# Transposing a block's aggregated rows two blocks later, with its sums three tiles later, in a graph layer on one core

## The chip, the cores and the metric

The kernel runs on one NeuronCore of a Trainium2 chip. The engines that matter are TensorE (PE, matmuls and transposes; PEld are its weight loads), VectorE (DVE), ScalarE (ACT), GpSimd (POOL, which here issues the indirect DMAs that gather rows) and SyncE (SP, which issues the plain DMAs). Each runs its own list of instructions in order, and they wait for each other by semaphores. The metric is the device time of one launch in microseconds.

## The reference, cut to what matters

12,500 nodes with 256 features, 212,500 edges (`src`, `dst`, sorted by `dst`). Everything is float32.

```python
xn = layernorm(x)
# graph part: mean over the edges into each node
summed = segment_sum(xn[src], dst, N)
agg = summed / max(counts, 1)
g = relu(agg @ W_l.T + b_l + xn @ W_r.T) + xn
# linear attention over all nodes, 8 heads of 32
q, k = elu(xn @ wq + bq) + 1, elu(xn @ wk + bk) + 1
v = xn @ wv + bv
kv, k_sum = einsum('lhd,lhe->hde', k, v), k.sum(rows)
a = (q @ kv) / (q @ k_sum + 1e-6) @ wo + bo
x1 = x + g + a
y = layernorm(x1)
# experts: the mean of y over all nodes picks 2 of 8, both are applied to every node
top2, gates = route(mean(y) @ Wr + br)
out = x1 + layernorm(sum(gate_e * (gelu(y @ W1_e + b1_e) @ W2_e + b2_e)) + y) * gamma + beta
```

## The kernel before

First the rows of x are normalised and stored as a table of two float16 parts each, so that one gather fetches a row (stage 1, to about 106 us). Then come 49 blocks of 256 nodes. The edges of a block are 34 tiles of 128 edges, in 8 batches (`BATCH`: tiles 0, 4, 8, 13, 17, 21, 25 and 30 begin one). For each tile GpSimd issues one indirect DMA (L728) that gathers 128 rows into one of 34 slots of a ring, VectorE makes one-hot matrices of the destinations, and TensorE adds the tile's rows into the block's sums with two matmuls (L1364, L1365). GpSimd may reuse the slots of a batch when TensorE has used them (`batch_used`) and when ScalarE has copied the row numbers of that batch (`indices`, L803), so it can be at most one block ahead.

Between the tiles TensorE does the dense work of the blocks. A number `k` of the tile says when: the tables `DENSE`, `BASE` and `TURN_...` in the code set it. Blocks 0 to 9 carry the keys of the attention (`key_work`), blocks 10 to 19 the dense work of two blocks each (`double_work`), and blocks 20 to 48, the late ones, the dense work of one block each (`dense`, and `dense_last` for 48). In a late block b, before the tile given:

- tiles 1 and 2: the mixed product of b-1 (normalised queries by M, L1190 with M_s), waits for VectorE's `qhat_made`
- tile 6: xn of b is transposed (L1166)
- tile 10: the sums of b-1 are transposed (`turn_sums`, L1245), after VectorE joined the strips and ScalarE scaled them (L843)
- tiles 14 and 15: queries of b (L1174)
- tiles 18 and 19: neighbour product of b-1 (L1190 with mats). It closes the output in PSUM, and its signal is `o_made`
- tiles 26 and 27: normalisers of b (L1183)
- tile 28: y of b-1 is transposed (`turn_y`, L1234), waits for `y_made`
- tiles 32 and 33: base of b (L1201 and what follows), waits for `x1_made` of b-1

Behind `o_made` of b-1 stands this chain: ScalarE's Relu (`rectified`, L868), VectorE's addition to x1 (`middle`, L1671) and its statistics (L1456 to L1486), ScalarE's normalisation to y (`block_y`, L875), TensorE's transposes (L1234) and ScalarE's copy of them into the resident yT with the sum over the block (`block_yT`, L883). Only one buffer holds y and one PSUM bank the transposes; the bank also holds the queries, which wait for `yt_ready`. VectorE normalises the queries (L1688, L1690, L1692) after the statistics of the block. ScalarE's order within a late block is that of `stage3`. The strips that it takes (L836) are the partial sums that TensorE left in two PSUM banks; a batch that begins with tile 13, 21 or 30 overwrites one of them.

All engines run the late blocks by `over_late`: a loop over pairs of blocks, 20 to 45, and then 46 to 48 in straight line. After the blocks the router picks the experts, and stage 5 (from about 2670 us) applies them.

## Time and profile before

| | |
|---|---|
| median of 3 runs | 3235.05 us (3232.57 to 3248.78) |
| profiled execution | 3237.19 us |
| its span | 3235.7 us |
| TensorE busy | 2207.4 us (68%) |
| GpSimd busy | 1658.8 us (51%) |
| VectorE busy | 1379.4 us (43%) |
| ScalarE busy | 946.4 us (29%) |

The shares are averages over stages with different limits. In the profile's 40 slices of 81 us GpSimd is 5 to 6 tenths busy until slice 32, that is through all the blocks, and idle after it; TensorE is 5 to 7 tenths busy until then and 9 in stage 5. The granted clock of TensorE is 6 to 8 tenths through the blocks and 9 or more in stage 5. A wait is put down to the engine whose signal ended it; "remote" means that no instruction of this core was found for it, "issue" that the profile shows nothing that it waited for.

### The profile page before, as it was taken

How to read it: one execution, taken by the hardware profiler on the slowest of the kernel's cores; microseconds unless marked ns; L12 is line 12 of the kernel's file. 1: busy time of each engine (PE TensorE's matmuls, PEld its weight loads, DVE VectorE, ACT ScalarE, POOL GpSimd, SP SyncE). 2: the span in 40 equal slices, each digit the busy share in tenths (PEclk: the TensorE clock that was granted, in tenths of full speed). 3: DMA queues.
4: the chain of work that ended last, by engine and by line, in shares of the span. 5: the costliest groups of instructions: out<-in, count | busy, mean ns of one | idle time of the engine just before them, and what ended most of it. 6: DMA issues, size and time to landing. Idle time of an engine off the chain costs nothing.

```text
span 3235.7 us, 35853 instructions
## 1 busy us (share of the span) xinstructions
PE 2207.4 (68%) x11008; PEld 1640.0 (51%) x11008; DVE 1379.4 (43%) x3095; ACT 946.4 (29%) x2217; POOL 1658.8 (51%) x1903
## 2 busy tenths in 40 slices
PE   6467665767677776555556566455555559999998
PEld 2255554544455554333434344343343448999997
DVE  8223222334444453232423333323243246677777
ACT  6323222212222221111111111111111125655555
POOL 6666666665656566666666666666666620000000
PEclk9788877878878786777768677676776779999999
DMA  9533333233333333333333333333333322222121
GB/s 304 176 109 115 115 114 103 81 99 111 111 108 113 109 115 109 101 105 103 105 105 101 107 100 106 104 100 106 103 105 104 102 72 75 71 65 78 58 78 61
DMA packets 205192, 340.33 MB, mean 105 GB/s; under 512 B 33117, under 2 KB 151130, under 8 KB 205114
## 3 DMA queue, kind: packets, MB, share of 16 engines
q0 software_dynamic: 80160, 219.14, 23.5%
q1 hardware_dynamic: 124538, 119.81, 11.5%
q8 instruction: 43, 0.70, 0.1%
q10 hardware_dynamic: 416, 0.39, 0.1%
q14 instruction: 35, 0.29, 0.0%
HBM read 288.01 MB, written 51.20 MB: 105 GB/s over the span
## 4 chain that ended last, share of the span: by engine, by line
PE 38%; another core or an unknown queue 32%; issue 14%; ACT 7%; DVE 6%; DMA 1%; ACTq 0%; DVEq 0%; POOL 0%; SPq 0%
PE pd L1408 8%; PE pc L1393 4%; PE pa L1393 4%; PE pd L1190 4%; PE pd L1068 3%; PE pd L1201 2%; PE pa L1365 2%; PE pa L1364 2%; PE pc L1078 2%; PE pd L1174 1%; PE pd L1204 1%; PE pd L1205 1%; PE pc L1245 1%; PE pd L1234 1%
## 5 line engine op out<-in xcount | busy, mean ns | idle before, releaser
L728 POOL DMA_INDIRECT ring<-xn_table,idxb x1661 | 1598.9, 963 | 921.1 <-issue 537.1
L1408 PE MATMUL pd<-parts 128*128 128x256 f32 (+1 forms) x1568 | 312.3, 282 | 2.9 <-DVE parts L1877 2.9
L1234 PE MATMUL pd<-ident,work 128*128 128x128 f32 x196 | 44.3, 367 | 359.3 <-ACT work L875 318.8
L1190 PE MATMUL pd<-mats,work 128*128 128x256 f32 x784 | 260.5, 460 | 27.7 <-issue 17.1
L836 ACT ACTIVATE ring<-pa 128x257 f32<-128x257 f32 x196 | 75.2, 384 | 645.9 <-remote 364.3
L1408 PEld LDWEIGHTS pd<-parts 128*128 128x128 f32 (+1 forms) x1568 | 253.1, 188 | 11.9 <-DVE parts L1877 4.0
L1365 PE MATMUL pa<-ring 128*128 128x257 f16 x828 | 238.6, 307 | 29.2 <-issue 29.1
L1364 PE MATMUL pa<-ring 128*128 128x256 f16 x828 | 237.0, 305 | 25.4 <-issue 25.1
L1364 PE MATMUL pa<-ring,ohh 128*128 128x256 f16 x833 | 229.3, 296 | 34.6 <-issue 34.4
L1365 PE MATMUL pa<-ring,ohh 128*128 128x257 f16 x833 | 230.5, 297 | 18.9 <-issue 18.6
L1190 PEld LDWEIGHTS pd<-mats,work 128*128 128x128 f32 x784 | 156.5, 221 | 160.0 <-issue 129.0
L1234 PEld LDWEIGHTS pd<-ident,work 128*128 128x128 f32 x196 | 30.3, 186 | 376.0 <-ACT work L875 333.5
L1408 PE MATMUL pd<-W_lo_t,parts 128*128 128x256 f32 x784 | 219.7, 280 | 0.0
L1201 PE MATMUL pd<-blo_b,ones 1*128 1x512 f32 x196 | 151.9, 862 | 80.7 <-DVE work L1671 52.0
L1671 DVE TENSOR_TENSOR work<-work,pd 128x512 f32<-128x512 f32 x49 | 33.6, 686 | 386.0 <-ACT work L868 244.1
L1647 DVE TENSOR_TENSOR ring<-ring 64x514 f32<-64x514 f32 x49 | 33.6, 686 | 362.9 <-ACT ring L836 309.6
L1078 PE MATMUL pc<-yT 128*128 128x257 f32 x392 | 116.6, 449 | 76.1 <-DVE yT L1504 44.7
L1690 DVE RECIPROCAL work<-work 128x512 f32<-128x512 f32 x49 | 164.3, 3353 | 1.7
L1496 DVE TENSOR_TENSOR yT<-pd,yT 128x512 f32<-128x512 f32 x49 | 33.9, 692 | 293.8 <-PE pd L1068 194.4
L1068 PE MATMUL pd<-mats,yT 128*128 128x256 f32 x392 | 117.3, 452 | 60.4 <-ACT yT L788 59.1
L1408 PEld LDWEIGHTS pd<-W_lo_t,parts 128*128 128x128 f32 x784 | 147.2, 188 | 9.0
L868 ACT ACTIVATE work<-pd 128x512 f32<-128x512 f32 x49 | 29.3, 597 | 383.7 <-remote 369.6
(228 smaller groups left out, 4353.7 us busy)
## 6 DMA issues: line engine op xcount, KB each, us to landing
ring<-xn_table,idxb POOLq DMA_INDIRECT x1661
yT<-in_x SPq DMA_DIRECT2D x40, 512.0 KB
xn_table<-ring SPq DMA_DIRECT2D x24, 512.0 KB, 5.2
x_rows<-work SPq DMA_DIRECT2D x48, 256.0 KB
y_rows<-work SPq DMA_DIRECT2D x48, 256.0 KB
work<-y_rows SPq DMA_DIRECT2D x24, 512.0 KB, 4.2
work<-x_rows SPq DMA_DIRECT2D x24, 512.0 KB, 3.6
out<-work SPq DMA_DIRECT2D x24, 512.0 KB, 3.1
```

Source lines behind the costliest of these rows:

```text
L728: pool.indirect_dma_start(out=msgs[:, k, 0:PARTS * D], out_offset=None, in_=xn_table[:, :], in_offset=bass.IndirectOffsetOnAxis(ap=idxb[:, ...
L836: nc.scalar.activation(strips[:, (NS * u + t + 1) % KEPT, 0:D + 1], pa[:, t % 2, 0:D + 1], ACT.Copy)\
L1068: ins = mm(pd[0:n, 2 + pr, (t % 2) * D:(t % 2 + 1) * D], xTb[kq % 2][:, c, t * P:t * P + n], wk_s[:, c, :], start=c == 0, stop=c == C - 1)
L1078: ins = mm(pc[:, c, 0:KXW], phi[0:n, t, c * P:(c + 1) * P], xnb[kq % 2][0:n, t, :], start=kq == 0 and t == 0, stop=kq == NQ and t == len(T ...
L1190: ins = mm(pd[:, 2 + h, at:at + D], a[:, c * BN + h * P:c * BN + (h + 1) * P], w[:, c, :], start=False, stop=last and c == C - 1, skip_gro ...
L1201: mm(o, ones[0:1, :], blo_b[0:1, :], start=True, stop=False, skip_group_check=True)
L1234: ins = nc.tensor.transpose(pd[:, 1, c * BN + h * P:c * BN + h * P + n], yr[0:n, h * D + c * P:h * D + (c + 1) * P], ident[0:n, 0:n])
L1364: mm(pa[:, t % 2, 0:D], oh_halves[k // (SLOTS // 2)][:, slot, :], msgs[:, k, 0:D], start=begins, stop=False, skip_group_check=True)
L1365: ins = mm(pa[:, t % 2, 0:D + 1], oh_halves[k // (SLOTS // 2)][:, slot, :], msgs[:, k, D:2 * D + 1], start=False, stop=ends, skip_group_ch ...
L1393: ins = mm(hbank(f)[:, 0:w], wp[:, e, c, fc * P:(fc + 1) * P], yp[u][:, c, 0:w], start=c == 0 and wp is W1_hi and yp is y_hi, stop=c == C ...
L1408: ins = mm(pd[0:n, 2 * u + t // 2, (t % 2) * D:(t % 2 + 1) * D], hp[:, t * P:t * P + n], wp[:, f, :], start=f == 0 and t % 2 == 0 and hp i ...
L1690: V.reciprocal(qb, qb).then_inc(s["nrm_rec"], 1)
```

## The change

In the late blocks TensorE transposes y of block b-2 before tile 4 of block b, instead of y of block b-1 before tile 28. ScalarE's copy of it (`block_yT`) moves to the place behind the first strip. Block 20 has none of it; block 48 does b-2 at tile 4 and still b-1 before its last tile. The transposes of the sums go from tile 10 to tile 13 and the neighbour product from tiles 18 and 19 to 21 and 22 (except in block 48). ScalarE takes the strip of the second pair of batches (`take_strip(b, 1, u)`) ahead of the Relu instead of behind it. Blocks 20 and 21 are written out ahead of the loop, which now runs over 22 to 45.

```diff
--- before.py
+++ after.py
@@ -329,7 +329,9 @@
 
         def over_late(eng, body):
 
-            with eng.Fori(DELAY, (NB - 3) // 2) as i:
+            for b in range(2 * DELAY, 2 * DELAY + 2):
+                body(b, b % 2)
+            with eng.Fori(DELAY + 1, (NB - 3) // 2) as i:
                 body(2 * i, 0)
                 body(2 * i + 1, 1)
             for b in range(NB - 3, NB + 1):
@@ -899,17 +901,20 @@
                 block_xn(b, u)
                 numbers(0, 1)
                 take_strip(b, -1, u)
+                if not is_int(b, 2 * DELAY):
+                    block_yT(b - 2)
                 block_xnT(b)
                 scale_sums(b - 1, 1 - u)
                 numbers(2)
                 take_strip(b, 0, u)
                 block_queries(b)
                 numbers(3, 4)
+                take_strip(b, 1, u)
                 rectified(b - 1)
-                take_strip(b, 1, u)
                 block_y(b - 1)
                 numbers(5, 6, 7)
-                block_yT(b - 1)
+                if is_int(b, NB - 1):
+                    block_yT(b - 1)
                 take_strip(b, 2, u)
 
             def copy_sums(d):
@@ -1247,10 +1252,10 @@
                 ins.then_inc(s["agg_made"], 1)
 
             DENSE = {1: (mixed_product, 0, 1), 2: (mixed_product, 1, 1), 14: (queries, 0, 0), 15: (queries, 1, 0),
-                     18: (neighbour_product, 0, 1), 19: (neighbour_product, 1, 1), 26: (normalizers, 0, 0),
+                     21: (neighbour_product, 0, 1), 22: (neighbour_product, 1, 1), 26: (normalizers, 0, 0),
                      27: (normalizers, 1, 0)}
             BASE = (32, 33)
-            TURN_SUMS, TURN_X, TURN_Y = 10, 6, 28
+            TURN_SUMS, TURN_X, TURN_Y = 13, 6, 4
 
             LAST_DENSE = {1: (mixed_product, 0, 1), 2: (mixed_product, 1, 1), 10: (queries, 0, 0), 11: (queries, 1, 0),
                           18: (neighbour_product, 0, 1), 19: (neighbour_product, 1, 1), 22: (normalizers, 0, 0),
@@ -1259,11 +1264,13 @@
 
             def dense_last(k, u):
                 b = NB - 1
-                if k == TURN_SUMS - 1:
+                if k == TURN_Y:
+                    turn_y(b - 2)
+                if k == 9:
                     turn_sums(b - 1, 1 - u, pc[:, 1, :])
                 if k == TURN_X - 1:
                     turn_xn(b)
-                if k == TURN_Y:
+                if k == LAST - 1:
                     turn_y(b - 1)
                 if k in LAST_BASE:
                     base(b, LAST_BASE.index(k), u)
@@ -1277,8 +1284,8 @@
                     turn_sums(b - 1, 1 - u, pc[:, 1, :])
                 if k == TURN_X:
                     turn_xn(b)
-                if k == TURN_Y and late:
-                    turn_y(b - 1)
+                if k == TURN_Y and not is_int(b, 2 * DELAY):
+                    turn_y(b - 2)
                 if k in BASE:
                     base(b, BASE.index(k), u)
                 if k in DENSE:
```

TensorE's list, loop body of the late blocks, an even block, around tiles 26 to 29, before (L1234 are the transposes of y, L1183 the normalisers):

```order
L1364 MATMUL pa<-ring 128x256
L1365 MATMUL pa<-ring 128x257
L1183 MATMUL pd<-work,KS_s 128x256
L1364 MATMUL pa<-ring 128x256
L1365 MATMUL pa<-ring 128x257
L1183 MATMUL pd<-work,KS_s 128x256
L1364 MATMUL pa<-ring 128x256
L1365 MATMUL pa<-ring 128x257
L1234 MATMUL pd<-ident,work 128x128 x4
L1364 MATMUL pa<-ring 128x256
L1365 MATMUL pa<-ring 128x257
```

The same place after (the lines are those of the changed kernel: L1371 and L1372 are the tile's matmuls, L1188 the normalisers):

```order
L1371 MATMUL pa<-ring 128x256
L1372 MATMUL pa<-ring 128x257
L1188 MATMUL pd<-work,KS_s 128x256
L1371 MATMUL pa<-ring 128x256
L1372 MATMUL pa<-ring 128x257
L1188 MATMUL pd<-work,KS_s 128x256
L1371 MATMUL pa<-ring 128x256
L1372 MATMUL pa<-ring 128x257
L1371 MATMUL pa<-ring 128x256
L1372 MATMUL pa<-ring 128x257
```

The four transposes are gone from there, and tile 28 follows tile 27. They now stand behind the fourth tile of the block (tile 3), where before only the next tile stood:

```order
L1371 MATMUL pa<-ring,ohh 128x256
L1372 MATMUL pa<-ring,ohh 128x257
L1371 MATMUL pa<-ring,ohh 128x256
L1372 MATMUL pa<-ring,ohh 128x257
L1233 REGISTER_ALU
L1239 MATMUL pd<-ident,work 128x128 x4
L1361 REGISTER_ALU
L41 REGISTER_ALU
L1371 MATMUL pa<-ring,ohh 128x256
L1372 MATMUL pa<-ring,ohh 128x257
```

L1239 are the four transposes of y. Further on in the same list, around tiles 19 to 22, the neighbour product (L1195 with mats) after the change:

```order
L1371 MATMUL pa<-ring 128x256
L1372 MATMUL pa<-ring 128x257
L1371 MATMUL pa<-ring 128x256
L1372 MATMUL pa<-ring 128x257
L1195 MATMUL pd<-mats,work 128x256 x2
L1361 REGISTER_ALU
L41 REGISTER_ALU
L1371 MATMUL pa<-ring 128x256
L1372 MATMUL pa<-ring 128x257
L1195 MATMUL pd<-mats,work 128x256 x2
L1371 MATMUL pa<-ring 128x256
L1372 MATMUL pa<-ring 128x257
```

It stands between tile 20 and tile 21 and between 21 and 22; before, its halves stood between 17 and 18 and between 18 and 19.

ScalarE's list, the same even block, from the copy of the row numbers to the copy of xn turned, before:

```order
L803 ACTIVATE idxb<-edges 128x4
L803 ISA
L803 ACTIVATE idxb<-edges 128x4
L835 REGISTER_ALU
L836 ACTIVATE ring<-pa 128x257
L849 ACTIVATE work<-pd 128x512
L843 ACTIVATE ring<-ring,cnts 128x256 x2
```

and after (L838 is the strip, L885 the copies of y turned, L851 the copy of xn turned, L845 the scaling):

```order
L805 ISA
L805 ACTIVATE idxb<-edges 128x4
L837 REGISTER_ALU
L838 ACTIVATE ring<-pa 128x257
L882 REGISTER_ALU
L885 ISA
L885 REGISTER_ALU
L885 ACTIVATE yT,ysum<-pd 128x256
L885 ISA
L885 ACTIVATE yT,ysum<-pd 128x256
L851 ACTIVATE work<-pd 128x512
L845 ACTIVATE ring<-ring,cnts 128x256 x2
```

The copies of y now stand between the first strip and the copy of xn turned; before they stood at the block's end. In the second half the strip now precedes the Relu (L870):

```order
L805 ACTIVATE idxb<-edges 128x4
L805 ISA
L805 ACTIVATE idxb<-edges 128x4
L837 REGISTER_ALU
L838 ACTIVATE ring<-pa 128x257
L870 ACTIVATE work<-pd 128x512
L41 REGISTER_ALU
L877 ACTIVATE work<-work,nmr,rstd 128x256 x2
```

Before, the Relu came first and the strip behind it.

## Rows read from the trace of the kernel before

**Rows 1.** Stretches: us, then each engine's busy us (and instructions), clock, DMA share, GB/s.

```profile
154.00:617.00 463.00, 310.66 (x1533) 241.25 (x1534) 127.49 (x216) 127.41 (x285) 293.25 (x303) 0.81 0.36 107
...
1211.00:2576.00 1365.00, 764.49 (x3456) 519.58 (x3456) 458.64 (x973) 235.47 (x758) 879.80 (x918) 0.72 0.35 104
```

**Rows 2.** Groups by line in 1211 to 2576 us, columns as in part 5.

```profile
L728 POOL DMA_INDIRECT ring<-xn_table,idxb x918 | 879.8, 958 | 485.0 <-issue 310.4 <-remote 131.8 <-ACT idxb L803 30.9
...
L1234 PE MATMUL pd<-ident,work 128*128 128x128 f32 x108 | 29.4, 426 | 342.5 <-ACT work L875 302.0 <-issue 40.5
...
L883 ACT ACTIVATE yT<-pd 128x256 f32 (+1 forms) x54 | 20.2, 379 | 81.4 <-remote 58.9 <-PE pd L1234 17.2 <-issue 5.2
...
L883 ACT ACTIVATION_READ_ACCUMULATOR yT<-pd (+1 forms) x54 | 10.7, 199 | 0.0
```

**Rows 3.** Waits in 1211 to 2576 us: us in total, times, longest.

```profile
PE pd L1234 <- ACT work L875: 302.0, 24, 18.9
...
ACT work L868 <- remote: 297.5, 23, 18.1
...
PE pc L1245 <- ACT ring L843: 106.4, 27, 12.0
...
POOL ring L728 <- ACT idxb L803: 30.9, 29, 6.2
```

**Rows 4.** Timeline of TensorE, block 37: start us, us, what [idle before <-releaser].

```profile
2079.32 1.03 PE L1190 MATMUL pd<-mats,work 128*128 128x256 f32 x4
...
2082.93 0.28 PE L1365 MATMUL pa<-ring 128*128 128x257 f16 x1
...
2098.12 1.12 PE L1234 MATMUL pd<-ident,work 128*128 128x128 f32 x4 [14.92 <-ACT work L875]
...
2100.88 2.07 PE L1201 MATMUL pd<-blo_b,ones 1*128 1x512 f32 x2
...
2106.85 1.12 PE L1201 MATMUL pd<-blo_b,ones 1*128 1x512 f32 x2
...
2109.96 0.27 PE L1364 MATMUL pa<-ring,ohh 128*128 128x256 f16 x1
...
2110.18 1.03 PE L1190 MATMUL pd<-M_s,work 128*128 128x256 f32 x4
```

**Rows 5.** Timeline of ScalarE, blocks 37 and 38.

```profile
2091.51 0.60 ACT L868 ACTIVATE work<-pd 128x512 f32<-128x512 f32 x1 [11.99 <-remote]
...
2096.98 1.09 ACT L875 ACTIVATE work<-work,nmr,rstd 128x256 f32<-128x256 f32 x2 [2.20 <-DVE nmr L1486]
...
2114.00 1.09 ACT L830 ACTIVATE work<-work,nmr_a,rstd_a 128x256 f32<-128x256 f32 x2 [13.48 <-remote]
...
2117.50 0.91 ACT L843 ACTIVATE ring<-ring,cnts 128x256 f32<-128x256 f32 x2 [1.06 <-DVE cnts L1656]
```

**Rows 6.** Timeline of GpSimd, gathers for blocks 37 and 38.

```profile
2050.84 0.94 POOL L728 DMA_INDIRECT ring<-xn_table,idxb  x1 [2.10 <-ACT idxb L803]
...
2090.41 0.94 POOL L728 DMA_INDIRECT ring<-xn_table,idxb  x1 [0.30 <-issue]
...
2095.17 0.94 POOL L728 DMA_INDIRECT ring<-xn_table,idxb  x1 [3.82 <-remote]
...
2110.36 0.95 POOL L728 DMA_INDIRECT ring<-xn_table,idxb  x1 [0.30 <-issue]
...
2114.62 0.94 POOL L728 DMA_INDIRECT ring<-xn_table,idxb  x1 [3.32 <-issue]
```

**Rows 7.** Timeline of VectorE, block 37.

```profile
2092.31 0.69 DVE L1671 TENSOR_TENSOR work<-work,pd 128x512 f32<-128x512 f32 x1 [11.65 <-issue]
...
2102.30 0.69 DVE L1692 TENSOR_TENSOR work<-work 128x512 f32<-128x512 f32 x1
```

**Rows 8.** Two short stretches behind TensorE's wait, columns as in rows 1.

```profile
2098.00:2106.00 8.00, 7.88 (x21) 4.93 (x22) 6.90 (x7) 1.48 (x9) 6.17 (x7) 0.50 0.47 139
2106.00:2113.00 7.00, 6.95 (x34) 4.57 (x32) 0.00 (x0) 0.00 (x0) 4.08 (x5) 0.96 0.33 103
```

## The prediction

> **What bounds the kernel now.** I began with where the changed code runs. Only the last 29 of 49 blocks go through the late order, and the view of stretches puts 27 whole ones, blocks 21 to 47, between 1211 and 2576 us [rows 1]: 918 gathers, that is 27 times 34, in 1365 us, so 50.6 us a block and 42% of the span. TensorE is busy for 764 us of them, GpSimd for 880 us; nobody is full.
>
> Next comes what a block would take if nobody waited for anybody. The groups by line, read for this stretch, give 958 ns for a gather [rows 2], and the timeline shows 0.30 us between two gathers of one run [rows 6]. So 34 gathers need 34 x 1.258 = 42.8 us. GpSimd's idle time before gathers is 485.0 us; 918 x 0.30 = 275 of it is that spacing, and the remaining 210 us, 7.8 us a block, is GpSimd standing still because a slot of the ring is still in use or its row numbers are missing. That is the ceiling of what any reordering on TensorE can win here: 27 x 7.8 = 210 us.
>
> Then the waits of the stretch [rows 3]. The longest of TensorE is the one the change is aimed at: 302.0 us in 24 waits before the transposes of y, L1234, released by ScalarE's normalised rows, L875. It looks like 12.6 us each. But ScalarE's Relu, L868, which needs only the signal of TensorE's neighbour product, waited 297.5 us too, and no instruction is named as its releaser.
>
> One block shows why; take block 37 in the timeline. TensorE's last neighbour product starts at 2079.32 and its last tile before the transposes at 2082.93 [rows 4], yet the Relu that waits for that product starts at 2091.51 [rows 5]. The signal is 11 us later than the row. GpSimd had just ended its run: its gather of 2090.41 is the last one before 2095.17 [rows 6]. Further on the same again: TensorE's base is over by the tile at 2109.96 [rows 4], but ScalarE's first instruction of the next block, which waits for its signal, starts at 2114.00 [rows 5], after GpSimd's run that ended with the gather of 2110.36 [rows 6]. So TensorE's signals arrive late while GpSimd issues, in this block and in many others, and this lateness is not a wait for y. What y really costs begins at 2091.51: Relu 0.60, addition at 2092.31 [rows 7], statistics up to the normalisation of 2096.98 [rows 5], transposes at 2098.12 [rows 4]. That is 6.6 us of the 14.92 that the row shows.
>
> Perfetto Trace Analysis in the Trainium skill (Per-instruction lifecycle) says that a TensorE row runs from the start of its reads to an end that is computed and not observed. By that rule the row's end at 2080.4 would say nothing of when the product's signal went out, and the trace agrees, with 2091.51 beside it. Taken at their face the rows would give 12.6 us a block, more than the ceiling; by the signal they give 6.6.
>
> **The change part by part.** *The transposes of y go from before tile 28 of the next block to before tile 4 of the one after that.* Four instructions as before, 0.426 us each in the stretch (29.4 us over 108 [rows 2]), no more and no fewer. The rows of y are made 6.6 us after the Relu, and tile 4 of the next block comes, by what follows, some 14 us after it: 7 us in hand, so the wait for y is gone. What is late next? After the transposes come tiles 28 to 31 and the base of tile 32, which needs x1, the addition of 2092.31 that ends at 2093.00. So TensorE now stands at the base until Relu's start + 1.5 us. From the first base to the mixed product of the next block's tile 1 it needs 2110.18 - 2100.88 = 9.3 us, two bases and three tiles [rows 4]. That is 1.5 + 9.3 = 10.8 us after the Relu. The mixed product also needs the normalised queries, which VectorE ends at 2102.30 + 0.69 = 2102.99, 11.5 us after the Relu [rows 7]; neither VectorE's nor ScalarE's part of that chain moves. So the mixed product starts at +11.5 instead of 2110.18 - 2091.51 = +18.7. TensorE's path through a block is 7.2 us shorter, with a small new wait of 0.7 us for the queries in it.
>
> *The sums are transposed three tiles later, and the neighbour product with them.* TensorE waited 106.4 us there in 27 waits, 3.9 us each [rows 3], for ScalarE's scaling. Three more tiles ahead of it cover 3 x 0.22 us at the upper clock (2109.96 to 2110.18 is a tile [rows 4]) up to 3 x 0.44 at the lower one: 0.7 to 1.3 us less wait, but the neighbour product then comes three tiles later and with it everything behind the Relu. I count the two as zero.
>
> *ScalarE's copies of y turned* (L883, two copies and two reads of the accumulator, 20.2 + 10.7 us in 27 blocks, 1.1 us a block [rows 2]) now stand between the strip and the copy of xn turned. They lie beside VectorE's joining of the strips, for which ScalarE waited 1.06 us before the scaling of 2117.50 [rows 5]. So some 1.1 us of them is covered; they cost 0 if they fit there, and at worst 1.1 us on the way to the sums, which the three tiles pay back.
>
> *The second strip is taken ahead of the Relu.* Its wait is the fifth batch (tile 20), ahead of the product (tile 22), so it holds nothing up. Nothing is gained either: tile 30 needs it, and that is far.
>
> *Two blocks stand ahead of the loop* instead of in it, with the same instructions. Block 48 keeps its transposes at tile 28, so its wait stays.
>
> **What 7.2 us on TensorE are worth.** This is the doubtful step. TensorE is a whole ring behind GpSimd, and a block's length is 42.8 us plus GpSimd's pauses. TensorE is busy for 764 / 27 = 28 us of a block [rows 1]; with signals on time it would keep up with 42.8 us before as well as after. The pauses come from the late signals, which mostly end only when GpSimd itself has run dry. After each pause TensorE gets its signals through for some time, and until now it spent 6.6 us of that time waiting for y. In block 37 the pauses are 3.82 - 0.30 = 3.5 us before tile 17 and 3.32 - 0.30 = 3.0 us before tile 30, and in block 36 1.8 us for row numbers [rows 6]. The pause before tile 30 is the one that the change can remove: tiles 28 to 33 no longer stand behind y. The one before tile 17 stays, and the removed one may come back as a pause before tile 0. The lower end is 0 us a block; the nearest row for it is the stretch of the first ten blocks, which has no transposes of y at all and still needs 463 / 303 x 34 = 52.0 us a block [rows 1]. The upper end is 7.2 us a block. I take 2.6, a third of the 7.8 us of pauses, nearer to the lower end because that row is the only one of a stretch without this wait.
>
> Sum: 27 x 2.6 = 70 us. The profiled execution took 3237.19 us, its span 3235.7; 3237.2 - 70 = 3167. The median of the timed runs is 2.1 us below the profiled one, so 3165.
>
> **Clock.** In the 8 us after the 14.92 us of idling TensorE had 0.50 of its clock, 1.2 GHz, and 0.96 in the 7 us behind them [rows 8]. It will go on idling, now before the base, so I take nothing for it. TensorE: Matmul & The Clock Gate in the Trainium skill (HAM oscillation) says that idle gaps between bursts send the array back to the lower clock each time; were there no gap left, the first base would take what the second did at the upper clock, 2.9 us (2106.85 to 2109.96 without a tile) instead of 5.6 (2100.88 to 2106.85 without one) [rows 4]. The mixed product would still wait for the queries at +11.5, so by both the sum is the same until VectorE's chain is shorter.
>
> **Rivals.**
> *The whole gain.* Late signals are only a consequence of TensorE being behind; once it catches up 7.2 us a block GpSimd hardly pauses. 27 x 7.2 = 194 us, 3041; down to the half of it, 3135. For it: there are blocks in which the signal came with the row (the Relu's wait without a releaser is found in 23 of 27, not in all [rows 3]). Against it: the first stretch. Chance 0.21.
> *No change.* The pauses are set by how many signals get through between two runs of GpSimd, so the removed pause returns at tile 0 or 4 at the same 3.0 us: 3219 to 3251. For it: 52.0 us a block without y. Chance 0.20.
> *Slower.* The row numbers of batches 5 to 7 are copied by ScalarE behind y, that is over 6.6 us behind the Relu (2091.51, and y is done at 2098.07 [rows 5]), and the Relu now follows a product that is three tiles later. In block 36 GpSimd already paused 2.10 us for them after four gathers; the waits on these copies are 30.9 us in 29 cases [rows 3, 6]. If the product comes 1.3 us later relative to the release of batch 4, and the copies of y ahead of xn turned add 1.1, every block gains up to 2.4 us of pause: 27 x 2.4 = 65 us, 3300 at its far end. It decides as soon as that pause exceeds the one saved before tile 30. Chance 0.16.
> *Not what it says.* If y were not ready at tile 4 a wait would stand there too; with 7 us in hand I give that no chance of its own.
>
> **Numbers.** Forecast (1 to 4 us a block, 3127 to 3208) 0.43, whole gain 0.21, no change 0.20, slower 0.16. A measurement of this kernel tells about 0.5%, 16 us, from no change. Faster by more than that: 0.64; within: 0.20; slower: 0.16. The range reaches down to 6 us a block, 3075, and up to 3255; outside it are the best cases of the whole gain and most of the slower one. The likeliest case's own range is 3127 to 3208.
>
> **What would show it.** Right: L1234's counterpart has no wait on ScalarE's L875 in the loop; TensorE's largest wait stands before the bases on VectorE's x1; the mixed product shows short waits on VectorE's last multiplication; GpSimd's idle time before gathers in 27 blocks falls from 485 to about 415 us, and it is the pauses before tile 30 that are missing. Wrong: 485 us unchanged with pauses at other tiles (no change), a larger share of it before tile 21 released by ScalarE's copies of row numbers (slower), or under 350 us (whole gain).

## The result, and the profile after

| | before | after |
|---|---|---|
| median of 10 runs each, one after the other on one chip | 3233.8 us | 3310.6 us |
| lowest, highest | 3217.2, 3249.0 | 3284.0, 3345.3 |
| ratio, 95% interval | | 1.0222, 1.0186 to 1.0258 |
| profiled execution | 3237.19 us | 3322.7 us |
| blocks 21 to 47, first gather to first gather of 48 | 1364.4 us, 50.5 a block | 1450.3 us, 53.7 a block |

The change makes the kernel 2.2% slower; forecast were 3165 us, 2.2% faster. (One run after, 3345.3 us, fell into a slower state and is left out of the ratio, which compares means; the medians of all runs stand at 1.024.) The profiled executions differ by 85.5 us, and the 27 whole late blocks by 85.9 us: all of it is there. Chips differ by about 1%: the kernel before took 3201 to 3203 us on the chips of twelve experiments and 3239 on that of the other four (one_bank, four_banks, half_before, half_y). So the times below are given as ratios against the kernel before on the same chip.

The stretch of the late blocks after the change, as [rows 1] has it for before:

```profile
1208.80:2659.10 1450.30, 780.26 (x3480) 535.77 (x3480) 459.01 (x978) 233.93 (x760) 876.71 (x918) 0.70 0.33 98
```

The same 918 gathers, no more TensorE work worth speaking of (780 us against 764) at nearly the same clock (0.70 against 0.72). Nobody works longer; somebody stands longer. The groups by line say who:

```profile
L730 POOL DMA_INDIRECT ring<-xn_table,idxb x918 | 876.8, 955 | 576.5 <-issue 266.8 <-ACT idxb L805 198.9 <-remote 109.4
...
L1239 PE MATMUL pd<-ident,work 128*128 128x128 f32 x108 | 16.1, 272 | 0.0
```

GpSimd's idle time before gathers rose from 485.0 [rows 2] to 576.5 us, by 91.5. The share released by ScalarE's copies of the row numbers rose from 30.9 to 198.9 us [rows 2, 3]. The transposes of y (now L1239) wait for nothing: 302.0 us of idling went to 0.0. And the largest waits, in the view of waits of the same stretch (us in total, times, longest):

```profile
PE pc L1250 <- ACT ring L845: 320.5, 28, 16.3
ACT work L870 <- remote: 275.0, 25, 15.8
POOL ring L730 <- issue: 266.8, 845, 4.3
...
PE pd L1206 <- DVE work L1678: 201.5, 21, 12.5
```

The wait for y (302.0) is replaced by more waiting for the sums (106.4 to 320.5) and a new wait for x1 before the bases (201.5). ScalarE's Relu still waits 275 us without a named releaser, as it did before (297.5) [rows 3].

Where GpSimd stands, summed over the timeline of blocks 21 to 47 (idle time over 0.8 us less the 0.30 of spacing), by the tile before which it stands:

| tile | 0 | 4 | 8, 13 | 17 | 21 | 25 | 30 | all |
|---|---|---|---|---|---|---|---|---|
| before, us (times) | 19.8 (8) | 8.9 (3) | 17.7 (5) | 73.2 (20) | 22.2 (12) | 11.6 (3) | 50.9 (18) | 204 |
| after | 35.6 (14) | 53.6 (16) | 0 | 0 | 203.7 (26) | 4.0 (1) | 0 | 297 |

The pauses before tiles 17 and 30 are gone, 124 us of them, and the pause before tile 21 takes 181.5 us more; tiles 0 and 4 take 60.5 more, the others 25 less, 93 in all. One of them, in the timeline of GpSimd, ScalarE and TensorE after the change (start us, us, engine, line, what, [idle before and its releaser]):

```profile
2197.45 0.95 POOL L730 DMA_INDIRECT ring<-xn_table,idxb  x1 [0.30 <-issue]
2209.52 0.94 POOL L730 DMA_INDIRECT ring<-xn_table,idxb  x1 [11.12 <-ACT idxb L805]
...
2202.05 0.60 ACT L870 ACTIVATE work<-pd 128x512 f32<-128x512 f32 x1 [15.04 <-remote]
2207.45 1.09 ACT L877 ACTIVATE work<-work,nmr,rstd 128x256 f32<-128x256 f32 x2 [4.81 <-DVE nmr L1493]
2208.45 0.38 ACT L805 ACTIVATE idxb<-edges 128x4 int32 x3
...
2203.58 2.07 PE L1206 MATMUL pd<-blo_b,ones 1*128 1x512 f32 x2 [12.37 <-DVE work L1678]
```

GpSimd's last gather ends at 2198.40. The neighbour product's signal gets through 3.65 us later, when the Relu starts; y is behind it, the copies of the row numbers behind y, and the next gather starts 7.47 us after the Relu: 3.65 + 7.47 = 11.12 us of standing. Now the gathers of the same block, 39, in the kernel before:

```profile
2139.90 0.94 POOL L728 DMA_INDIRECT ring<-xn_table,idxb  x1 [0.31 <-issue]
2145.34 0.94 POOL L728 DMA_INDIRECT ring<-xn_table,idxb  x1 [4.50 <-remote]
...
2149.09 0.95 POOL L728 DMA_INDIRECT ring<-xn_table,idxb  x1 [0.30 <-issue]
2152.14 0.94 POOL L728 DMA_INDIRECT ring<-xn_table,idxb  x1 [2.10 <-ACT idxb L803]
...
2144.57 0.60 ACT L868 ACTIVATE work<-pd 128x512 f32<-128x512 f32 x1 [18.07 <-remote]
2151.07 0.38 ACT L803 ACTIVATE idxb<-edges 128x4 int32 x3
```

The Relu also comes 3.7 us after GpSimd has stopped (2140.84 to 2144.57), and the row numbers also need 7.6 us from there (2144.57 to 2152.14). But GpSimd stands before tile 17 here, for the slots of the batch of tiles 17 to 20. Four gathers, 5.0 us, run while y is made, and only 2.1 us of the chain are left before tile 21. The neighbour product stood at tiles 18 and 19, inside that batch, so one stop brought both signals. At tiles 21 and 22 it is behind that batch's release, and the stop comes before tile 21 with nothing left to issue during the chain.

The two cases are typical. Before, the Relu starts in all 27 blocks before GpSimd issues the gather of tile 17. After, it starts in 19 of them only when the gather of tile 20 has been issued, and from the Relu to the gather of tile 21 it is 7.5 us in the median.

### The profile page after: what moved, and what is told of

It reads as the page before. It is cut to its first block, busy times and chain, and to the rows that moved or that the text cites. A ratio compares the mean times of both kernels' runs of the same rounds, so it can differ in the third digit from the quotient of the medians.

```text
span 3321.2 us, 35755 instructions
## 1 busy us (share of the span) xinstructions
PE 2202.4 (66%) x11008; PEld 1642.3 (49%) x11008; DVE 1376.9 (41%) x3095; ACT 944.8 (28%) x2217; POOL 1659.7 (50%) x1903
## 4 chain that ended last, share of the span: by engine, by line
PE 43%; another core or an unknown queue 28%; issue 14%; ACT 7%; DVE 5%; DMA 1%; ACTq 0%; POOL 0%; SPq 0%; DVEq 0%; POOLq 0%
PE pd L1415 8%; PE pd L1195 6%; PE pc L1400 4%; PE pa L1400 4%; PE pd L1206 4%; PE pd L1073 3%; PE pa L1372 3%; PE pa L1371 2%; PE pd L1179 2%; PE pc L1083 2%; PE pd L1209 2%; PE pd L1210 2%; PE pc L1250 1%; PE pd L1188 1%
## 5 line engine op out<-in xcount | busy, mean ns | idle before, releaser
L1206 PE MATMUL pd<-blo_b,ones 1*128 1x512 f32 x196 | 162.8, 922 | 319.5 <-DVE work L1678 248.1
L838 ACT ACTIVATE ring<-pa 128x257 f32<-128x257 f32 x196 | 74.5, 380 | 821.2 <-remote 520.2
L1195 PE MATMUL pd<-mats,work 128*128 128x256 f32 x784 | 271.4, 476 | 29.2 <-issue 20.1
L1250 PE MATMUL pc<-ident,ring 128*128 128x128 f32 x160 | 38.9, 389 | 321.3 <-ACT ring L845 321.3
L1371 PE MATMUL pa<-ring 128*128 128x256 f16 x828 | 217.2, 285 | 45.7 <-issue 38.2
L1195 PEld LDWEIGHTS pd<-mats,work 128*128 128x128 f32 x784 | 162.9, 230 | 168.6 <-issue 138.2
L1372 PE MATMUL pa<-ring,ohh 128*128 128x257 f16 x833 | 224.3, 291 | 30.2 <-issue 30.1
L1371 PE MATMUL pa<-ring,ohh 128*128 128x256 f16 x833 | 223.1, 290 | 27.2 <-issue 19.2
L1372 PE MATMUL pa<-ring 128*128 128x257 f16 x828 | 218.3, 286 | 32.1 <-issue 32.0
L1678 DVE TENSOR_TENSOR work<-work,pd 128x512 f32<-128x512 f32 x49 | 33.6, 686 | 474.6 <-ACT work L870 253.1
L1206 PEld LDWEIGHTS pd<-blo_b,ones 1*128 1x128 f32 x196 | 40.5, 256 | 360.9 <-DVE work L1678 265.9
L1250 PEld LDWEIGHTS pc<-ident,ring 128*128 128x128 f32 x160 | 26.0, 196 | 333.3 <-ACT ring L845 333.1
L1073 PEld LDWEIGHTS pd<-mats,yT 128*128 128x128 f32 x392 | 85.5, 230 | 130.7 <-ACT yT L790 95.3
```

The lines of the kernel that those rows point to most:

```text
L838: nc.scalar.activation(strips[:, (NS * u + t + 1) % KEPT, 0:D + 1], pa[:, t % 2, 0:D + 1], ACT.Copy)\
L1073: ins = mm(pd[0:n, 2 + pr, (t % 2) * D:(t % 2 + 1) * D], xTb[kq % 2][:, c, t * P:t * P + n], wk_s[:, c, :], start=c == 0, stop=c == C - 1)
L1195: ins = mm(pd[:, 2 + h, at:at + D], a[:, c * BN + h * P:c * BN + (h + 1) * P], w[:, c, :], start=False, stop=last and c == C - 1, skip_gro ...
L1206: mm(o, ones[0:1, :], blo_b[0:1, :], start=True, stop=False, skip_group_check=True)
L1250: ins = nc.tensor.transpose(to[:, c * BN + g * P:c * BN + (g + 1) * P], strips[:, NS * u + 2 * g + 1, c * P:(c + 1) * P], ident[:, :])
L1371: mm(pa[:, t % 2, 0:D], oh_halves[k // (SLOTS // 2)][:, slot, :], msgs[:, k, 0:D], start=begins, stop=False, skip_group_check=True)
```

## The experiments

The theories that the expectations name:

- of the loss: A, the row numbers that ScalarE copies behind the Relu and y; B, TensorE's own path; C, the early transposes or ScalarE's order.
- of why the early transposes gained nothing: D, GpSimd's stops cost the same whatever TensorE's path is; E, TensorE's path sets the block; F, that path is well under 50 us and GpSimd's issuing holds the signals; G, each round trip of the strips costs a stop.
- of what fills a block: P, the gathers and a constant 7 us of pauses; Q, something that goes with neither; R, pauses that shrink with the gathers down to TensorE's path.

All runs are edits of the kernel before or the kernel after. Expected times in us were reckoned from 3234 us for the kernel before. "Block" is the mean over blocks 21 to 47, "pauses" GpSimd's idle time before gathers less 0.30 us for each. Both come from one profiled execution, which for after_sums10, y_only and half_before was 24, 18 and 19 us under the median of its runs; the ratios come from all runs.

**after_numbers**: the row numbers ahead of the Relu.

```diff
                 take_strip(b, 1, u)
+                numbers(5, 6, 7)
                 rectified(b - 1)
                 block_y(b - 1)
-                numbers(5, 6, 7)
```

> The changed kernel with ScalarE's copies of the row numbers of batches 5 to 7 put ahead of the Relu instead of behind y. Theory A (row numbers): the changed kernel is 77 us slower because GpSimd stands at tile 21 until ScalarE has passed the Relu and y, and the Relu now waits for a product that stands behind the release of batch 4 instead of ahead of it; its waits on these copies are 198.9 us against 30.9 before. Then the pauses before tile 21 that are released by ScalarE go, and at least half of the 168 us more: 3145 to 3235 us. Theory B (TensorE's own path: waits for the sums 320.5 us and for x1 201.5 us): the row numbers are only where the lateness shows, the pause moves to the ring slots, 3290 to 3320 us. Theory C (the y transposes and their copies in front of xn turned): as B, 3290 to 3320.

Measured: ratio 1.0022 (0.9989 to 1.0055), a block 49.7 us. GpSimd's waits of the late blocks:

```profile
POOL ring L730 <- issue: 310.9, 857, 4.0
POOL ring L730 <- remote: 102.6, 33, 4.9
POOL ring L730 <- PE pa L1372: 30.1, 14, 4.3
POOL ring L730 <- ACT idxb L805: 22.0, 14, 5.7
```

Of the 198.9 us for row numbers 22.0 are left, GpSimd's idle time is 465.6 us instead of 576.5, and the 2.2% are gone. B and C, which expected 3290 us or more (1.017), fall.

**after_sums10**: `TURN_SUMS` 10 and the neighbour product at tiles 18 and 19 again.

```diff
-                     21: (neighbour_product, 0, 1), 22: (neighbour_product, 1, 1), 26: (normalizers, 0, 0),
+                     18: (neighbour_product, 0, 1), 19: (neighbour_product, 1, 1), 26: (normalizers, 0, 0),
-            TURN_SUMS, TURN_X, TURN_Y = 13, 6, 4
+            TURN_SUMS, TURN_X, TURN_Y = 10, 6, 4
```

> The changed kernel with the sums transposed before tile 10 and the neighbour product at tiles 18 and 19 again; the transposes of y stay two blocks on at tile 4 and ScalarE's order stays as changed. Theory A: the product is ahead of the release of batch 4 again, the row numbers come in time, GpSimd's pause before tile 21 falls from 8 us to about 2 us: 3150 to 3240 us. Theory C (the moved transposes of y, or ScalarE's new order, cost the time): 3290 to 3320 us.

Measured: 1.0028 (1.0003 to 1.0054), a block 49.7 us. So either of the two repairs takes the loss away by itself: it needs the product behind the batch's release and the row numbers behind the product.

**before_sums13**: only this part of the change, in the kernel before.

```diff
-                     18: (neighbour_product, 0, 1), 19: (neighbour_product, 1, 1), 26: (normalizers, 0, 0),
+                     21: (neighbour_product, 0, 1), 22: (neighbour_product, 1, 1), 26: (normalizers, 0, 0),
-            TURN_SUMS, TURN_X, TURN_Y = 10, 6, 28
+            TURN_SUMS, TURN_X, TURN_Y = 13, 6, 28
```

> The kernel before with only the sums moved from tile 10 to 13 and the neighbour product from tiles 18 and 19 to 21 and 22, in the late blocks. Theory A: this part alone makes it slow, y stays at tile 28: 3290 to 3340 us, with the pauses of GpSimd before tile 21 of some 8 us. Theory C: it costs nothing, 3220 to 3245 us. If y's transposes and the late product add up, since y is then made even nearer to tile 28, up to 3360 us.

Measured: 1.0123 (1.0076 to 1.0170), half the loss. It lies between the theories: A's least, 3290 us, is 1.017, and C's most, 3245 us, is 1.003. GpSimd's group:

```profile
L728 POOL DMA_INDIRECT ring<-xn_table,idxb x919 | 882.0, 960 | 496.1 <-issue 295.2 <-ACT idxb L803 79.7 <-PE pa L1365 61.8
```

79.7 us of waits for the row numbers lie between the 30.9 of before and the 198.9 of after. The late product alone makes the pause before tile 21 113.6 us in 21 blocks. The rest comes only together with the early transposes: with them GpSimd stops before tile 21 in 26 of 27 blocks. What steers the stops to that tile I can't show.

**before_numbers**: the row numbers ahead of the Relu in the kernel before.

```diff
+                numbers(5, 6, 7)
                 rectified(b - 1)
                 take_strip(b, 1, u)
                 block_y(b - 1)
-                numbers(5, 6, 7)
```

> The kernel before with only the copies of the row numbers of batches 5 to 7 put ahead of the Relu. Theory A: GpSimd waits 30.9 us for them in the late blocks, so 0 to 31 us are to be had: 3203 to 3234 us. Theory B: the pauses are set by TensorE's late signals and this one comes back at another tile: 3225 to 3240 us.

Measured: 1.0027 (1.0000 to 1.0054). The pause before tile 21 is 1.5 us in all 27 blocks (22.2 before), that before tile 30 84.5 (50.9 before): nothing was gained and a removed pause came back elsewhere, as B expected of this run.

**after_both**: the diffs of after_numbers and after_sums10 at once.

> The changed kernel with both repairs: the row numbers of batches 5 to 7 copied ahead of the Relu, and the sums before tile 10 with the neighbour product at tiles 18 and 19. So it has the early y transposes and none of the late row numbers. Theory D (stops): a late block takes 42.8 us of gathers and about 2.3 stops of GpSimd, each about 3 us because TensorE's held signals get through only then; neither the wait for y nor the row numbers sets their number, so 0.995 to 1.005 of the kernel before. Theory E (each repair alone hides what the other would give, y's 6.6 us a block then come through): 0.96 to 0.985 of the kernel before.

Measured: 0.9980 (0.9951 to 1.0009), a block 49.6 us, as D expected; E's 0.985 is outside.

**y_only**: as after_sums10, and the Relu ahead of the strip again. Of the change only y's transposes, their copies on ScalarE and the two blocks ahead of the loop are left.

```diff
+                rectified(b - 1)
                 take_strip(b, 1, u)
-                rectified(b - 1)
```

> The changed kernel with the sums before tile 10, the neighbour product at tiles 18 and 19, and the Relu ahead of the second strip again: of the change only y's transposes two blocks on (with their copies on ScalarE) and the two blocks ahead of the loop are left. Theory D: no difference, 0.995 to 1.005 of the kernel before. If the strip ahead of the Relu had cost what the early y brought: 0.97 to 0.99.

Measured: 1.0003 (0.9975 to 1.0030), a block 49.6 us. This is the part the prediction took to be worth 70 us. TensorE's waits in it:

```profile
PE pa L1371 <- ACT ring L838: 215.0, 23, 11.0
PE pc L1250 <- ACT ring L845: 211.4, 27, 14.3
```

The 302.0 us for y are gone, and 215.0 us for a strip's PSUM bank and 105 us more for the sums stand in their place. The order of strip and Relu shows nothing either: 1.0028 and 1.0003 overlap.

**thin**: after_both with less work on TensorE (the queries are cut in the same way).

```diff
             def product(a, w, at, d, h, last=False):
-                for c in range(C):
+                for c in range(1):
```

> after_both with less work on TensorE: the products of mixed queries, neighbours and xn and the queries take only the first of their two halves of the inner dimension, in all blocks, so 16 matmuls of 24 fewer... in numbers, 12 of 24 of L1195 and 4 of 8 of L1179 less per block, about 5.5 to 8 us of TensorE's 28 us a block (the output then lacks those halves). Theory D: TensorE's path is not what sets the block, GpSimd's stops stay at about 2.3 a block: within 1% of after_both. Theory E (TensorE's path sets the block): 29 late blocks by 5.5 us and half as much in the ten double blocks, 0.93 to 0.95 of after_both.

Measured: 0.9862 (0.9825 to 0.9898), so 1.2% below after_both, a little over the 1% of D and far from E. A late block takes 49.3 us against 49.6; the ten blocks of double work, where TensorE is fuller, take 49.9 against 52.6, and that is 27 of the 38 us. In the late blocks TensorE is busy for 710 us instead of 796, and they get 0.3 us shorter each.

**ahead7**: GpSimd one batch less ahead.

```diff
-                    wait(pool, s["batch_used"], NBT * b + q - AHEAD + 1)
+                    late = not (isinstance(b, int) and b < 2 * DELAY)
+                    wait(pool, s["batch_used"], NBT * b + q - AHEAD + (2 if late else 1))
```

> The kernel before with GpSimd one batch less ahead in the late blocks: a batch waits for the release seven batches back, not eight. Nothing else is changed, TensorE has the same work and the same order. Theory D: GpSimd comes to a stop after runs some 4 tiles shorter, 10 instead of 14 tiles, so about 3.3 stops a block instead of 2.3, each 3 us: 27 x 3 = 81 us more, 1.015 to 1.035 of the kernel before. Theory E (TensorE's path with its wait for y sets the block, gathers have slack behind it): TensorE does not come earlier or later, 0.995 to 1.01.

Measured: 1.0010 (0.9973 to 1.0048). 61 stops instead of 69, of 3.2 us; they moved from tiles 17 and 30 to 13 and 25, one batch earlier. So D's picture, which expected 1.015 to 1.035, was half right: a stop costs 3 us, but the length of the ring does not set how many there are.

**one_bank**: after_both with a stricter wait before each strip, from block 22 on.

```diff
-                            wait(pe, s["strip_taken"], NS * b + t)
+                            wait(pe, s["strip_taken"], NS * b + t + (0 if isinstance(b, int) and b < 2 * DELAY + 2 else 1))
```

> The kernel with both repairs (after_both), but in the late blocks a strip is begun only when ScalarE has taken the one just before it, as if one PSUM bank held the strips instead of two. It adds one kind of round trip TensorE, ScalarE, TensorE, four times a block. Theory G (a block takes 42.8 us plus one stop of GpSimd of about 3.3 us for each time TensorE's chain of round trips has to get a signal through; with two banks TensorE can run 17 tiles between two stops, 2 x (17 x 1.258 + 3.3) = 49.4 us, which is what all kernels with the repairs take): 8.5 tiles between two stops, four stops, 4 x (8.5 x 1.258 + 3.3) = 56 us a block, 27 x 6.4 = 173 us more, 1.045 to 1.06 of the kernel before. Theory D of the first jobs without the round trips: each costs its own 1 to 1.5 us on a TensorE that has slack, 0.995 to 1.01.

Measured: 1.0038 (1.0001 to 1.0076), a block 50.8 us. G falls: against after_both's ratio of 0.9980, four more round trips a block cost 0.6% of the kernel, about 0.7 us a block, not 6.4.

**four_banks**: after_both with a PSUM bank for each strip, from block 22 on. To free the banks, the one-hots' row of numbers is read from SBUF and the sums are turned into another bank.

```diff
+        def bank(b, t):
+            if not wide(b):
+                return pa[:, t % 2, :]
+            return (pa[:, 0, :], pc[:, 0, :], pc[:, 1, :], pa[:, 1, :])[t % 4]
```

> The kernel with both repairs, and from block 22 on the four strips of a block have a PSUM bank each, so that TensorE waits only for the strip four back. For this the one-hots compare with the row of numbers in SBUF instead of PSUM, and the sums are turned into the first bank of the output group, ahead of the normalisers, which then wait for VectorE's copy of them. Theory G, strips the tightest round trip: one stop a block less, 46 to 48 us a block, 0.98 to 0.985 of the kernel before. If the other round trips (xn turned, sums, normalisers, which stand as close) need the same two stops: 0.995 to 1.005, TensorE's 170 us of waits for the strips are gone and stand at another place. VectorE's reads from SBUF could also slow GpSimd: 1.0 to 1.02.

Measured: 0.9958 (0.9933 to 0.9983), a block 49.9 us. The wait for strips is gone and the stops are not (58, of 3.0 us; after_both had 54, of 3.3). By its ratio it is the fastest whole kernel of this study, though its interval overlaps that of after_both: 0.4% under the kernel before, 2.6% under the changed one.

**half_before, half_y**: GpSimd gathers only every other tile, in the kernel before and in y_only. TensorE still runs every tile, half of them on rows left in the slots.

```diff
                     for k in batch_tiles(b, q):
+                        if k % 2 and not (isinstance(b, int) and b < 20):
+                            continue
```

> The kernel before with GpSimd gathering only the even tiles in the late blocks (17 of 34; TensorE still runs all 34 tiles, the odd ones on rows left in their slots, so the sums are not the reference's). All else and TensorE's work and order are as before. GpSimd then needs 21.4 us a block and is idle for more than half of it. Theory F (TensorE's path with signals on time is well under 50 us, and GpSimd's issuing is what holds the signals): a late block takes 28 us of TensorE's work, 6.6 us for y, 3 to 4 us for the sums and little else, 38 to 42 us, so 0.90 to 0.93 of the kernel before, and the Relu follows the product's row within 1.5 us. Theory E (TensorE's path with its waits is 50 us by itself): a block stays at 48 to 50.5 us, 0.99 to 1.0.

> The same cut of the gathers in y_only (y's transposes two blocks on at tile 4, all else as before). Together with half_before it measures what the early transposes are worth to TensorE when its signals come on time. The prediction's 7.2 us a block: a block takes 5 to 8 us less than in half_before, 29 x 6.6 = 190 us. If a wait for the strips, the sums or x1 takes y's place at once, 0 to 2 us a block.

Measured: half_before 2784.6 us, 0.8620 (0.8588 to 0.8652), 33.6 us a block; half_y 2594.9 us, 0.8007 (0.7969 to 0.8044), 27.7 us a block. half_before is under what E and even F (0.90) allowed, so F has the path still too long. Nor does the Relu follow the product's row within F's 1.5 us; it takes 3.3 us in the median. half_y met its expectation of 190 us less. Their late blocks (us; busy us and instructions of PE, PEld, DVE, ACT, POOL; clock; DMA share; GB/s) and the wait that makes the difference, half_before first:

```profile
1207.00:2112.80 905.80, 695.23 (x3458) 489.76 (x3456) 455.46 (x973) 234.84 (x756) 443.26 (x460) 0.82 0.31 90
...
PE pd L1241 <- ACT work L882: 104.8, 23, 10.9
```

then half_y:

```profile
1202.80:1949.80 747.00, 616.87 (x3458) 458.12 (x3457) 457.41 (x973) 230.78 (x752) 442.96 (x459) 0.95 0.37 109
...
PE pc L1257 <- ACT ring L852: 65.8, 27, 4.0
```

Here the early transposes do what they were forecast to do for TensorE: 189.7 us less in the medians, which is 6.5 us for each of 29 blocks, and 5.9 us in each of the 27 blocks of the two profiles. The 5.9 us have two halves. TensorE's idle time falls from 210.6 to 130.1 us, 3.0 us a block, and its busy time for the same work from 695.2 to 616.9, 2.9 us a block, with the granted clock at 0.95 instead of 0.82.

**g30_before, g30_y, g26_before, g26_y**: the same two kernels with 30 and with 26 of 34 gathers (`k % 8 != 7`, `k % 4 != 3`).

> The kernel before with 30 of 34 gathers a block in the late blocks (every eighth left out; TensorE still runs all tiles, so the sums are not the reference's). Gathers need 30 x 1.258 = 37.7 us. Theory P (gathers plus a constant 7 us of pauses): 44.7 us a block against 50.1, 29 x 5.4 = 157 us less, 0.95 of the kernel before. Theory Q (something else holds a block at 49.5): 0.995 to 1.0. Theory R (pauses shrink with the gathers down to TensorE's own 34 us): under 0.94.

> The same 30 gathers with y's transposes two blocks on. Theory P: TensorE's path is not what the block waits for, so the same as g30_before within 0.5%. Theory R: some of y's 6 us begins to show, 1 to 3% less than g30_before.

> The kernel before with 26 of 34 gathers (every fourth left out): 32.7 us of gathers, less than TensorE's own path of 33.6 us. Theory P: 32.7 + 7 = 39.7 us a block, 29 x 10.4 = 302 us less, 0.905 to 0.91. Theory Q: 1.0. Theory R: about 34 to 36 us a block, 0.86 to 0.875.

> The same 26 gathers with y's transposes two blocks on, TensorE's own path 27.7 us. Theory P: as g26_before within 0.5%. Theory R: limited by the gathers, 33 to 34 us a block, 0.5 to 2% less than g26_before. If the full 6 us show, 174 us less than g26_before.

Measured: 0.9560 (0.9505 to 0.9616), 0.9472 (0.9419 to 0.9524), 0.9162 (0.9108 to 0.9216) and 0.9086 (0.9034 to 0.9137). GpSimd's groups of the late blocks, of g30_before and of g26_y:

```profile
L733 POOL DMA_INDIRECT ring<-xn_table,idxb x811 | 782.4, 965 | 434.5 <-issue 278.6 <-remote 108.3 <-ACT idxb L810 38.5
```

```profile
L735 POOL DMA_INDIRECT ring<-xn_table,idxb x703 | 675.2, 961 | 402.0 <-issue 209.5 <-remote 121.7 <-ACT idxb L812 56.9
```

Laid beside the full and the halved gathers, us a block:

| gathers a block | what they need | before: block, pauses | early y: block, pauses |
|---|---|---|---|
| 34 | 42.8 | 50.5, 7.8 | 49.6, 6.8 |
| 30 | 37.9 | 45.0, 7.1 | 44.4, 6.5 |
| 26 | 32.8 | 40.0, 7.3 | 39.8, 7.1 |
| 17 | 21.5 | 33.6, 12.2 | 27.7, 6.4 |

(The first cell of 34 is from the other chip.) Down to 26 gathers a block is what the gathers need plus 6.5 to 7.8 us. That a block is gathers and pauses holds by the way the two are counted; that the pauses stay near 7 us is the finding, and it is P's. With 17, when the gathers and 7 us would come to 28.5 us and TensorE's path of 33.6 us is longer, y's wait sets the block. Whether the 27.7 us of the early order are TensorE's path again, or the gathers with their pauses, these runs do not tell apart, so 5.9 us is the least by which the path got shorter.

P also expected the early order within 0.5% of the other, and that missed. Run against run it is 0.9% shorter at 30 and at 26 gathers (26 us in each pair, and all four runs lie under all four of the other); the single profiled blocks differ by 0.7 and 0.2 us. R, which expected 1 to 3% and 0.5 to 2%, is nearer there. So y's wait begins to count, by about 0.9 us a block of its 6, as soon as a few gathers are left out; with all 34 it is at 1.0003 (0.9975 to 1.0030).

## Why the prediction was wrong, step by step

- *The ceiling, 7.8 us of pauses a block*: right as a sum. The pauses are the right place to look, and the whole loss is in them.
- *Signals of TensorE are late while GpSimd issues*: the lateness is borne out. From the end of the neighbour product's last row to its signal among the semaphore events of the trace passed 13.1 us in the median of the 27 blocks before, 13.9 after, and 1.8 us in half_before. Perfetto Trace Analysis in the Trainium skill (Per-instruction lifecycle) says that such an end is computed; the trace agrees, since the same instructions part from their signals by 13.1 us here and 1.8 us there. That it mostly ends only when GpSimd has run dry holds in the kernel before, where the Relu starts in a stop of GpSimd in 17 of the 27 blocks and while it issues in 10, but not once y is early: in y_only it starts in a stop in 1 of 27. Nor do the gathers alone set the lateness: with the same 34 it is 7.8 us in y_only, 6.7 in thin and 18.0 in after_both.
- *The wait for y goes*: right, 302.0 to 0.0 us.
- *TensorE's path gets 7.2 us shorter*: near; 5.9 to 6.5 us at least, where the runs can see it (half_before against half_y). With signals on time TensorE does keep up with 42.8 us, as said: its block is 33.6 us. "TensorE's largest wait stands before the bases on VectorE's x1" was wrong: the sums take 320.5, x1 201.5 us.
- *What 7.2 us on TensorE are worth, 2.6 us a block*: **this step failed.** Its value at full gathers is about nothing: y_only 1.0003. I had named the right row against it, the first ten blocks with 52.0 us and no transposes of y [rows 1], and still took a third of the pauses. I should have read that row as the value. A block was GpSimd's gathers plus a sum of stops, 6.4 to 8.1 us in all kernels with 26 to 34 gathers and the row numbers in time, that hardly depends on TensorE's path: the early transposes take nothing measurable off it at 34 gathers and about 0.9 us at 30 and 26.
- *The sums and the product three tiles later: counted as zero*: **this step failed too**, and it made the sign. I weighed the three tiles as 0.7 to 1.3 us of TensorE's time. What they crossed was the release of the batch of tiles 17 to 20, and with it the stop at which their signal gets through. Alone they cost 1.2% (before_sums13), with the early y 2.2%.
- *The slower rival*: the mechanism was the right one, with its place (before tile 21, ScalarE's copies of the row numbers). Its price was mis-sized: at most 2.4 us a block, measured 6.7 there (203.7 less 22.2 us, over 27). As 124 us of pauses at tiles 17 and 30 went, and 60.5 came at 0 and 4, the net is 3.2 us a block (85.9 over 27). The sign that the prediction named for this rival, a larger share before tile 21 released by ScalarE's copies, is the one that showed. I had shifted the chain by TensorE's three tiles, where it shifts from one stop to another.
- *ScalarE's order* (strip ahead of the Relu, copies of y ahead of xn turned): costed at nothing in the sum, and nothing was seen (after_sums10 1.0028, y_only 1.0003).
- *Clock, nothing taken*: right for this kernel (0.72 to 0.70). The reason given, that TensorE would go on idling and the mixed product would wait for the queries either way, was not: where TensorE's path is the bound, half of the 5.9 us came from the clock, 0.82 to 0.95. TensorE: Matmul & The Clock Gate in the Trainium skill (HAM oscillation) says that idle gaps send the array back to the lower clock, and the trace agrees, with 210.6 us of idling at 0.82 and 130.1 at 0.95.

What stays open: why TensorE's signals come so long behind its rows, and why the stops add up to about 7 us a block whatever the ring's length (ahead7), the strips' banks (one_bank, four_banks) or TensorE's work (thin). half_before shows that the lateness falls with the gathers, but it leaves out their transfers along with GpSimd's issuing, so which of the two matters is not shown; and thin, with less work on TensorE and all gathers, has it at 6.7 us against 18.0 in after_both. Longer deliberate pauses of GpSimd at chosen tiles were not tried.

## What to carry to other kernels

A wait that is long in the profile is worth its length only on the engine that sets the pace; take away work from the other engine first (half the gathers here), and see whether the wait begins to count. Before a producer is moved past a release or a batch boundary, list what hangs behind its signal on every engine, however cheap (here three copies of 0.38 us in all, which a third engine needs), and put such copies ahead of any wait that they don't need.

## What the runs showed of the hardware that I had not expected

TensorE's signals come long behind their rows and crowd into GpSimd's stops. Of 349 signals of TensorE recorded in the late blocks of the kernel before, 177 came in a stop of GpSimd, though stops are 16.5% of the time, and 170 of these 1.5 to 4.5 us after the last gather's end; the other 172 came while it issued. For the neighbour product the median from row to signal is, in the kernel before and its cuts, 13.1 us with 34 gathers in 50.5 us, 10.7 with 30, 8.0 with 26 and 1.8 with 17. In y_only and its cuts it is 7.8 with 34, 6.5 with 30 and 4.5 with 26. In four_banks, where VectorE reads the one-hots' row of numbers from SBUF instead of PSUM, GpSimd's gather took 976 ns against 960 in one_bank on the same chip; what made the difference was not tried by itself.
